# A transformer block with mixture of experts: the way of 14 token tiles from their gate to the experts, re-ordered

## What was changed

It does six things, all at the end of G and in H.

1. The early turns go to PSUM bank 7 and ahead of the scores on PE; they wait for nothing of `take_o`, and the second `turn_p` of the step waits for the early copy instead. The last projection also writes bank 7.
2. The gate's weights are centred once: in step 8 of stage G DVE adds minus the mean of each column (`gate_centred`), and the later products with the mean fall away.
3. The logits lie in two PSUM banks, eight tiles (`SOON`) and six (`LATE`), and the choice is made in two parts, straight from PSUM. Tiles are now numbered by place and then batch.
4. The last halves of stage G are placed otherwise: `take_o` of half 29 behind four `normed`, the sum of half 31 ahead of the route, `weigh_v` 30, `turn_p` 31, `weigh_v` 31 and projection 15 between the ranks and the one-hot tables. The exponential of the 14 tiles moves into the loop, as do the weights (from tile 24).
5. The fetch ring has 32 tiles, the groups grow 1, 1, 1, 2, 3, 4, 5, 7, 8 ..., and the first gate and up goes ahead of the second turn.
6. `hall_rows` is stored once all 14 tiles are normed; the output goes out in 12 transfers, where it was in 9 (counting both last tiles).

```diff
@@ heads16_pe, PE
+                if L == "G" and k % 2 and 0 <= k // 2 + 1 - TURN_AT < B * EARLY_TURNS:
+                    pe.wait_ge(s("on_ready"), turned_early(k // 2 + 1 - TURN_AT) + done(L, "on_ready"))
...
+                if L == "G" and 0 <= g - TURN_AT < B * EARLY_TURNS:
+                    gate_turn_early(pe, g - TURN_AT)
                 if g + 1 < NG16:
                     scores(g + 1)
-                if L == "G" and 0 <= g - TURN_AT < 2 * EARLY_TURNS:
-                    gate_turn_early(pe, g - TURN_AT)
...
                 gate_turn(pe, 4)
                 gate_turn(pe, 5)
-                pe.wait_ge(sem("H_in"), LOADS["H"])
+                gate_turn(pe, 6)
+                pe.wait_ge(sem("H_step"), 1)
                 for m in range(EARLY_TURNS):
-                    gate_logits(pe, m)
-                gate_turn(pe, 6)
+                    mm = gate_logits(pe, m)
+                mm.then_inc(sem("H_table_ps"), 1)
+                for m in range(EARLY_TURNS, TB):
+                    mm = gate_logits(pe, m)
+                mm.then_inc(sem("H_table_ps"), 1)
                 weigh_v(2 * NG16 - 3)
-                gate_logits(pe, 4)
-                gate_logits(pe, 5)
-                gate_logits(pe, 6).then_inc(sem("H_table_ps"), 1)
                 turn_p(2 * NG16 - 2, HT)
                 project(NG16 - 2)
-                weigh_v(2 * NG16 - 2)
-                turn_p(2 * NG16 - 1, HT)
@@ heads16_act, ACT
                 gate_copy(act, 4)
                 gate_copy(act, 5)
-                take_o(2 * NG16 - 3)
                 gate_copy(act, 6)
@@ heads16_dve, DVE
+                if L == "G" and g == TURN_AT + 2:
+                    gate_centred(dve)
@@ names of the route
-        tile_of = lambda i: i // TB * HT + i % TB
+        tile_of = lambda i: i % B * HT + i // B
-        NFS, NBB, RING = 4, 8, 16
+        NFS, NBB, RING = 4, 8, 32
-        FETCH_AT = (0, 1, *range(3, NJT, 4), NJT)
+        FETCH_AT = (0, 1, 2, 3, 5, 8, 12, 17, *range(24, NJT, 8), NJT)
+        RING_PARTS = (FETCH_ROWS[:, 0:8, :], FETCH_ROWS[:, 8:16, :], packs["E"][:, 0:8 * D]..., MW["rows"])
-        EARLY_BANK, GATE_BANKS = 4, (0, 1, 2)
+        EARLY_BANK, GATE_BANKS = 7, (0, 1, 2)
-        TURN7_AT, LOGITS7_AT, CHOOSE7_AT, EXP7_AT, WEIGH7_AT = 2, 4, 22, 30, 34
+        TURN7_AT, LOGITS7_AT, CHOOSE7_AT, EXP7_AT, WEIGH7_AT, WEIGH_AT = 2, 4, 8, 18, 22, 24
@@ gate_turn_early
-            pe.wait_ge(sem("on_ready"), turned_early(i) - 1 + done("G", "on_ready"))
+        def gate_centred(dve):
+            dve.wait_ge(sem("on_ready"), turned_early(0) + done("G", "on_ready"))
+            gate = pk["H"]["gate"].rearrange("p (c e) -> p c e", c=DC)
+            nc.vector.tensor_tensor(gate, gate, MW["colsum"].rearrange("p (o e) -> p o e", o=1).to_broadcast([P, DC, NE]),
+                                    ALU.add).then_inc(sem("H_step"), 1)
@@ moe_pe, PE
             nc.tensor.matmul(COUNTS...).then_inc(sem("H_table_ps"), 1)
+            weigh_v(2 * NG16 - 2)
+            turn_p(2 * NG16 - 1, HT)
             weigh_v(2 * NG16 - 1)
+            project(NG16 - 1)
             for t in range(NS):
...
-            project(NG16 - 1)
...
             turn_rows(0)
             at = {0: expert(0)}
+            gate_up(0, at[0])
             turn_rows(1)
-            gate_up(0, at[0])
@@ moe_act, ACT
             for i in range(0, 4):
                 normed(i)
+            take_o(2 * NG16 - 3)
+            for i in range(4, 6):
+                normed(i)
             take_pT(2 * NG16 - 2)
-            for i in range(4, 8):
+            for i in range(6, NS):
                 normed(i)
             take_o(2 * NG16 - 2)
-            for i in range(8, NS):
-                normed(i)
             take_pT(2 * NG16 - 1)
             take_o(2 * NG16 - 1)
-            act.wait_ge(sem("H_step"), 3)
-            nc.scalar.activation(MW["pr"], MW["pr"], ACT.Exp)
...
                 if j == EXP7_AT:
+                    nc.scalar.activation(MW["pr"], MW["pr"], ACT.Exp)
                     nc.scalar.activation(MW["dpr"], MW["dpr"], ACT.Exp).then_inc(sem("p_ready"), 1)
@@ moe_dve, DVE
-            link(ve.tensor_tensor(by_b(MW["mcs"]), over_e(mean[:, :, 0]), MW["colsum"]..., ALU.mult))
...
+            weigh_sum(2 * NG16 - 1)
             norm_std_dve(dve, "H0", SPARSE)
...
+            def choose(part):
+                raw = LOGITS[part.start]
+                for t in range(part.start, part.stop):
+                    loose(ve.max(MW["top"][:, t, :], raw[:, t, :]))
+                ...
+                link(ve.tensor_tensor(MSEL[:, part], gt[:, part], eq[:, part], ALU.add))
             dve.wait_ge(sem("H_table_ps"), 1)
-            link(ve.tensor_tensor(pr, raw, MW["mcs"], ALU.subtract))
...
+            choose(SOON)
+            dve.wait_ge(sem("H_table_ps"), 2)
+            choose(LATE)
             x0 = SEL_PAD
...
-            weigh_sum(2 * NG16 - 1)
-            link(ve.tensor_tensor(pr, pr, MW["top"][:, :, 0:1].to_broadcast([P, NS, NE]), ALU.subtract))
-            ve.tensor_tensor(by_b(pr), by_b(pr), over_e(rstd[:, :, 0]), ALU.mult).then_inc(sem("H_step"), 1)
+            loose(ve.tensor_tensor(pr[:, SOON], LOGITS[SOON.start][:, SOON], top_of(SOON, 0), ALU.subtract))
+            ve.tensor_tensor(pr[:, LATE], LOGITS[LATE.start][:, LATE], top_of(LATE, 0), ALU.subtract).then_inc(sem("H_step"), 1)
...
+            link(ve.tensor_tensor(pr..., pr..., over_e(rstd[:, :, 0]), ALU.mult))
...
-                if j >= 4:
-                    weights(j - 4)
+                if j == 4:
+                    weights(0)
+                if j >= WEIGH_AT:
+                    weights(j - WEIGH_AT + 1)
@@ moe_sp, SP
+            sp.wait_ge(sem("xn_ready"), NS + done("H", "xn_ready"))
             for b in range(B):
-                sp.wait_ge(sem("xn_ready"), (b + 1) * TB + done("H", "xn_ready"))
                 sp.dma_start(hall_rows...)
...
-            for first, n in ((0, 2), (2, 2), (4, 3), (7, 2), (9, 2)):
-                store(first, n)
+            store(0, 2)
+            store(2, 2)
+            store(4, 1)
             sp.wait_ge(sem("H_last_y"), B * NE)
...
-            store(11, 2)
-            store(13, 1)
+            store(5, 1)
+            store(6, 1)
```

110 lines of the change are left out of this document (57 added, 53 removed).

## The computation

```python
x = x + jnp.tanh(g_xattn[3]) * _L3_xattn_ref(_layernorm(x), ctx, ctx, mask, fside, ...)
x = x + jnp.tanh(g_ffn[3]) * _L3_ffn_ref(_layernorm(x), gate_w, w1, w3, w2)

def _L3_ffn_ref(hidden_states, gate_w, w1, w3, w2):   # 16 experts, top 4, hidden 256, inner 128
    logits = jnp.einsum('th,eh->te', x, gate_w)
    probs = jax.nn.softmax(logits, axis=-1)
    topk_w, topk_idx = jax.lax.top_k(probs, TOP_K)
    topk_w = topk_w / jnp.sum(topk_w, axis=-1, keepdims=True)
    scores = ...                                       # topk_w at the chosen experts, else 0
    g = jnp.einsum('th,ehi->tei', x, w1)
    u = jnp.einsum('th,ehi->tei', x, w3)
    expert_out = jnp.einsum('tei,eih->teh', jax.nn.silu(g) * u, w2)
    return jnp.einsum('teh,te->th', expert_out, scores)
```

## Baseline

| | us |
|---|---|
| median of 3 runs | 1158.74 (1157.05 to 1162.85) |
| the profiled execution | 1162.29 |
| its span, first to last instruction | 1160.5 |
| PE busy in the span | 1045.6 (90%) |
| DVE busy | 762.9 (66%) |
| ACT busy | 546.9 (47%) |
| POOL busy | 444.5 (38%) |

### Profiler output for the unedited kernel

The page is one execution under the profiler, slowest core; times in us unless marked ns, Lnnn a source line. Parts: engine busy times, 40 slices in busy tenths (PEclk is TensorE's granted clock), DMA queues, the critical chain, the costliest instruction groups (busy, mean ns, idle before and its releaser), DMA issues.

```text
span 1160.5 us, 20413 instructions
## 1 busy us (share of the span) xinstructions
PE 1045.6 (90%) x7461; PEld 793.8 (68%) x7461; DVE 762.9 (66%) x2069; ACT 546.9 (47%) x1359; POOL 444.5 (38%) x420
## 2 busy tenths in 40 slices
PE   6789799998798999899999989999998885999997
PEld 5566588887346764676666778788766663788785
DVE  5999943337887967883746666445688876343367
ACT  3677433334536744673534331233276665465521
POOL 0489843310434420454000000000078842755775
PEclk9899899999799999999999989999999985999999
DMA  9500145510020000001000090000022202555854
GB/s 294 240 1 3 23 130 158 160 53 1 1 73 1 2 1 19 2 5 52 1 1 1 4 316 33 1 1 1 1 89 89 89 23 70 159 164 150 179 168 126
DMA packets 57929, 83.63 MB, mean 72 GB/s; under 512 B 21203, under 2 KB 49485, under 8 KB 55149
## 3 DMA queue, kind: packets, MB, share of 16 engines
q1 hardware_dynamic: 51165, 64.17, 17.1%
q0 software_dynamic: 6672, 18.23, 6.2%
HBM read 56.93 MB, written 25.44 MB: 71 GB/s over the span
## 4 chain that ended last, share of the span: by engine, by line
PE 53%; DVE 20%; issue 15%; POOL 6%; ACT 4%; DMA 1%; SPq 0%; DVEq 0%; POOLq 0%
PE ps L1573 5%; PE ps L940 5%; PE ps L953 5%; PE ps L2961 4%; PE ps L2313 4%; PE ps L2977 2%; DVE work L743 2%; PE ps L2324 2%; PE ps L3004 2%; PE ps L2391 1%; PE ps L2343 1%; PE ps L2357 1%; PE ps L417 1%; POOL work L2256 1%; PE ps L1334 1%
## 5 line engine op out<-in xcount | busy, mean ns | idle before, releaser
L2256 POOL TENSOR_TENSOR work<-work 128x512 f32<-128x512 f32 x64 | 65.4, 1042 | 122.1 <-DVE work L2054 122.1
L637 POOL TENSOR_TENSOR work<-work 128x624 f32<-128x624 f32 (+1 forms) x64 | 78.4, 1225 | 56.4 <-DVE work L744 55.5
L3372 POOL DMA_INDIRECT dpack<-hall_rows,tile_idx x71 | 67.7, 953 | 54.8 <-PE ps L2953 18.7
L2961 PE MATMUL ps<-big,work 128*128 x284 | 75.2, 388 | 0.5 <-ACT work L3084 0.5
L2197 ACT ACTIVATE work<-ps,work 128x256 f32<-128x256 f32 x128 | 59.0, 476 | 26.6 <-DVE work L2049 26.6
L3225 DVE TENSOR_TENSOR work<-work,ps 128x128 f32<-128x128 f32 x71 | 20.5, 288 | 74.2 <-ACT work L3088 74.1
L417 PE MATMUL ps<-pack_const,work 128*128 128x128 f32 (+2 forms) x320 | 50.3, 290 | 17.3 <-POOL work L637 12.7
L544 ACT COPY work<-ps 128x640 f32<-128x640 f32 x64 | 44.3, 692 | 44.2 <-PE ps L417 43.7
L1573 PE MATMUL ps<-work,pack_F 128*128 128x256 f32 x288 | 63.4, 379 | 0.7 <-ACT work L1635 0.7
L304 POOL TENSOR_TENSOR hall<-hall,mask_add 128x1232 f32<-128x1232 f32 x16 | 41.6, 2620 | 56.3 <-DMA hall<-in_fside 56.3
L1573 PEld LDWEIGHTS ps<-work,pack_F 128*128 128x128 f32 x288 | 54.4, 190 | 8.1 <-ACT work L1635 0.9
(11 more groups left out here) (576 smaller groups left out, 2817.3 us busy)
## 6 DMA issues: line engine op xcount, KB each, us to landing
masked_bias<-hall SPq DMA_DIRECT2D x8, 1232.0 KB, 5.2
dpack<-masked_bias SPq DMA_DIRECT2D x8, 1232.0 KB, 6.4
expert_rows<-work SPq DMA_DIRECT2D x35, 256.0 KB, 2.8
hall<-in_fside SPq DMA_DIRECT2D x8, 616.0 KB, 7.4
dpack<-in_pack_D SPq DMA_DIRECT2D x1, 4115.0 KB, 17.0
big<-in_w SPq DMA_DIRECT2D x4, 1024.0 KB, 11.4
big<-in_pack_B SPq DMA_DIRECT2D x1, 2052.0 KB, 11.0
pack_F<-in_pack_F SPq DMA_DIRECT2D x1, 2052.0 KB, 24.0
```

What stands on the lines that cost most here:

```text
L637: gp.tensor_tensor(p, p, A["rs"][:, k % 2, :].rearrange("p (h o) -> p h o", o=1).to_broadcast([P, HPC, SK[L]]), ALU.mult).then_inc(s("pn_r ...
L2256: nc.gpsimd.tensor_tensor(LW["p"][:, u, heads, :], LW["p"][:, u, heads, :], LW["rs"][:, u, heads].rearrange("p (h o) -> p h o", o=1).to_br ...
L2961: mm = nc.tensor.matmul(ps[:, GU_B[j % 2], 0:2 * INTER], MW["xT"][:, j % 2, c * P:(c + 1) * P], big[:, bass.ds(at + c * 2 * INTER, 2 * INT ...
L3372: gp.indirect_dma_start(out=fetched(j), out_offset=None, in_=hall_rows[:, :], in_offset=bass.IndirectOffsetOnAxis(ap=tile_idx[:, j:j + 1], ...
```

## Measured

Run time went down by 1.0%.

The changed kernel took **1147.82 us** in the median of four runs (1146.07 to 1148.67), where the kernel before took 1158.74. The ratio is 0.9899, with a 95% interval of 0.987 to 0.9927. That is 10.9 us less, where 13.5 were forecast; the time lies inside the range, 2.6 above the value.

A forecast was written before the change was run, and what follows sets the result against it. PE was taken as full nearly everywhere but around 940 to 990 us, where waits between engines bound the changed code. Gains 4.0 + 6.7 + 1.6 + 1.2 = 13.5 us gave a median of 1145.2 us, range 1141 to 1152.

The forecast's parts named there:

- Early turns, 4.0: Stage G: turning ahead of the scores removes ACT's wait and DVE's idling, 4.0 us net; bounds 1.5 and 5.9.
- a rule by which it could cost 1.3: Stage G: DVE with two SBUF inputs and GpSimd exclude each other; `gate_centred` up to 1.3 us, sum 12.5.
- Route, 6.7: Route: ranks no longer wait for POOL and come at 954.1, not 960.82; 6.7 us gained, bounds 3.0 and 7.5.
- the norms can end at 946.7 ... with the sum of half 31 (1.0) fitted in before: Route: with ACT free earlier, norms end at 946.7 rather than 949.5, DVE's 1.0 us sum fitting in before.
- Start, 1.6: Loop start: tile 3 comes 9.0 us after the first fetch, not 10.6; 1.6 us gained, bounds 0 and 3.0.
- the term for the clock: Loop start: PE limits tile 3, since two gate products before it take 1.92 us each at 1.2 GHz.
- Inside the loop, 1.2: Loop: no fetch waits for PE, less one more exponential; 1.2 us gained, bounds 0.9 and 2.6.
- the ring: Loop: with 32 slots DVE's 2.93 us wait for the first gather back goes, worth 1.5 us.
- the second exponential: Loop: one more exponential on ACT between two tables costs 0.3 us.
- End, 0: End: last gather lands at 1139.8, wanted at 1142.9, so the end moves with the loop and gives nothing back.
- The sum: Whole kernel: the four gains add up to 13.5 us, so the median becomes 1145.2 us.
- slower: Rival, loop: clock stays at 1.2 GHz, each tile costs another 1.63 us; 1169.7 at 15 tiles; chance 0.05.

The follow-up runs named there:

- turns_late: Changed kernel with PE's early turns behind the scores again, still in bank 7; 1154.3 us, ratio to before 0.9934.
- sum_after_norm: Changed kernel with DVE's sum of half 31 behind the reciprocal root and the norms' product, not ahead; 1143.82 us, ratio to before 0.9851.
- one_choice: Changed kernel with the choice of all 14 tiles in one part, behind all logits in one bank; 1147.91 us, ratio to before 0.9885.
- again: The changed kernel once more, unaltered, timed on the same chip as later runs; 1147.96 us, ratio to before 0.9875.
- warm: Changed kernel with five unread 512-column products on PE between the last one-hot product and the first fetched tile; 1145.89 us, ratio to before 0.9863.
- exp_idle: Changed kernel with the 14 tiles' exponential on ACT between its last one-hot scaling and the last tiles' root; 1144.4 us, ratio to before 0.9854.
- best: Changed kernel with the 14-tile exponential behind the one-hot scalings, half 31's sum behind the norms' product, four unread products before the loop; 1145.87 us, ratio 0.9855.

## Afterwards

### Why the prediction was right, point by point

- **Early turns, 4.0: right (4.20).** DVE idles 1.8 where 1.5 was forecast, and turns_late shows the mechanism. For `gate_centred` I took 0.3 against a rule by which it could cost 1.3; it took 0.18, with no POOL work beside it but for 0.02 us. The rule was not wrong but looked for in the wrong place. The product for the norms was held 1.0 us by POOL's division, and set free when the sum moved. The Trainium skill ("SBUF — State Buffer", Who interferes with whom) says that two operands from SBUF contend with a GpSimd instruction that reads it; the trace agrees at this product, and in that the maxima, whose one operand lies in PSUM, took 0.70 beside such a division in sum_after_norm.
- **Route, 6.7: right in size (6.18), with another limit.** The ranks came 12.35 us behind B, where the forecast (954.1 less 941.99) is 12.1. The step that failed is "the norms can end at 946.7 ... with the sum of half 31 (1.0) fitted in before", 4.71 behind B. They ended at 5.60: the sum kept DVE 0.6 us from ACT's root, which the numbers allowed for (by the forecast's own terms the root is there at 945.5, and DVE can't end the sum before 946.2), and released the POOL division that held the next product for 1.02, which had no term. So the sums of the choices ended 12.15 behind B, not 11.51, while PE, for which 12.1 was forecast, was through its projections at 11.33 (the logits ended at 7.35, not 7.9). The two misses partly cancel; that the ranks came so near is in part luck. From the counts to the cast 0.34 was lost (15.35, before 15.01), and not at projection 15: the first one-hot product starts 6.43 behind the counts in both kernels (953.48, before 967.88), and the last one ends at 14.90. The cast follows that end by 0.46 where it was 0.11 (and is 0.11 in one_choice); why is open.
- **Start, 1.6: got 0.81.** At tile 3, where the forecast was made, 1.17 was gained: it turned at 9.46, not 9.0. It waited for no fetch, as forecast; the term for the clock was too small: PE stayed at 1.2 GHz until 10.5 us behind the first fetch, as before. In again, where it rose 1.4 us sooner, the gain to the first down is 1.50.
- **Inside the loop, 1.2: got -0.17.** Both terms were right: the ring gave 1.71 (forecast 1.5), and the second exponential cost 0.28 (0.3). What failed is that the list was complete: the stall, 0.28 longer, was followed by 3.4 us at 1.2 GHz, which cost 1.77. In again, without that dip, the gain is 1.14.
- **End, 0: right.** The last gather started 5.1 us ahead of the last additions (1134.60), where it was 1.5 before.
- **The sum.** By the profile of again the parts add up to 12.9, by the first one to 11.0; 13.5 was forecast. Between the two profiles, of one kernel, lies mainly where the clock fell and rose (1.77 in the loop, less 0.38 at tile 50, and 0.69 at its start). The rival *slower* named the clock too, but as a lasting state; inside the loop it came as dips of 3.4 us.

### What to carry to other kernels

When a chain crosses from one engine to another, put an operation that nobody waits for behind the chain's next instruction, not ahead of it; and look at what it starts on an engine whose instruction can hold up the next one, as POOL's division did here. Where PE waits ahead of dense work, a few products that nobody reads can bring the clock back for it. Where such effects are 1 or 2 us, compare stretches between the same instructions, several profiles of each kernel: the time of the whole can't tell them.

### What the runs showed of the hardware

- PE has the same logit products in all 13 profiles with the changed route, yet the granted clock fell to 1.2 GHz anywhere between 2.8 and 6.1 us behind B, in the middle of these thin products (16 columns). The 56 of them took 6.6 us where it fell late (warm, 6.1) and 9.7 where it fell early (exp_idle, 2.8):

```profile
935.25 6.64 PE L2929 MATMUL ps<-dpack,pack_F 128*128 128x16 f32 x56
```
```profile
935.22 9.69 PE L2929 MATMUL ps<-dpack,pack_F 128*128 128x16 f32 x56
```

- The point A, behind some 840 us of the same code, moved by 7 us between profiles (839.18 to 846.25). The runs of one kernel scatter by as much (1.8 to 8.9 us between the fastest and the slowest of an edit), but only profiled runs show where it arises. The clock has a part in it: again and best, the last to reach A, had 54.6 and 58.0 us at 1.2 GHz ahead of it, the changed kernel 47.8. It is not all: exp_idle had 37.5 and came to A 0.8 us later than the changed kernel.
- The stall of about 1.5 us at the exponentials (0.78 and 0.70) was followed by 3.4 us at 1.2 GHz in three of ten profiles. What decides it stays open.
- A DVE product of 14 columns took 1.19 us beside a POOL division of 1.22, and 0.17 alone: the small instruction in a chain pays for the large one beside it.
